# A graph layer on one core: SyncE fetches 20 row tiles instead of ten, and TensorE leaves four tiles out

### Which function is being tuned?

```python
def _L0_gnn_ref(x, edge_index, edge_attr, W1, b1, W2, b2):
    src = edge_index[0]
    dst = edge_index[1]
    msg = jax.nn.relu(x[src] + edge_attr)
    agg = jax.ops.segment_sum(msg, dst, num_segments=x.shape[0])
    h = x + agg
    h = jax.nn.relu(h @ W1 + b1)
    return h @ W2 + b2
...
h = jnp.maximum(_layernorm(x, axis=-1), 0.0)
x = x + _L0_gnn_ref(h, edge_index, edge_attr_64, L0_gnn_W1, L0_gnn_b1, L0_gnn_W2, L0_gnn_b2)
```

### What was edited?

SyncE fetches 20 row tiles, 28 rows behind each key load and 16 behind each edge load. The tiles fall into all four slots, so all four have the spare column that had been in two; in a chunk without a row tile the columns 1 to 13 are used. In 16 of the 20 chunks the row tile takes the place of one of GpSimd's gathers, as before; in the other four (every fifth, from the third on) it takes the place of one of TensorE's candidates tiles, and GpSimd keeps its nine. SyncE waits, before the first row of a tile, for the sum of the chunk that had the last row tile in that slot.

```diff
-PE_TILES = (4, 4, 4, 4)
-PE_FIRST = (4, 4, 4, 4)
...
+PE_MAX = 4
...
-ROW_SLOTS = (3, 1)
-ROWS_AT = (16, 6)
+ROWS_AT = (28, 16)
 ROWS_A_LOAD = 16
 ROW_TILES = (TURNS - 1) * PAIRS * sum(ROWS_AT) // P
-ROW_CHUNKS = [((-(-P * (k + 1) // sum(ROWS_AT)) - 1) // PAIRS + 1, ROW_SLOTS[k % 2]) for k in range(ROW_TILES)]
+
+
+def row_chunk(k):
+
+    half = -(-P * (k + 1) // sum(ROWS_AT)) - 1
+    return half // PAIRS + 1, half % PAIRS * PAIR + (k + 1) % PAIR
+
+
+ROW_CHUNKS = [row_chunk(k) for k in range(ROW_TILES)]
+PE_SPARED = ROW_CHUNKS[2::5]
...
 def pe_tiles(t, u):
-    return PE_FIRST[u] if t == 0 else PE_TILES[u]
+    return PE_MAX - int((t, u) in PE_SPARED)
...
+def row_before(k):
+
+    t, u = ROW_CHUNKS[k]
+    before = [turn for turn, slot in ROW_CHUNKS[:k] if slot == u]
+    return before[-1] * SLOTS + u if before else None
...
-        gath_wide = [sb(f"gath{u}", [P, TILES_PER_CHUNK + (u in ROW_SLOTS), D]) for u in range(SLOTS)]
+        gath_wide = [sb(f"gath{u}", [P, TILES_PER_CHUNK + 1, D]) for u in range(SLOTS)]
...
-            shift = int(u in ROW_SLOTS and not row_tiles(t, u))
+            shift = 1 - row_tiles(t, u)
             return gath_wide[u][:, shift:shift + TILES_PER_CHUNK, :]
...
+                    if p == 0 and row_before(k) is not None:
+
+                        sp.wait_ge(summed, row_before(k) + 1 + SLOTS)
```

More of the change, by code:

```diff
@@ L66 @@
 WEIGHT_LOADS = 9
-PE_TILES = (4, 4, 4, 4)
-PE_FIRST = (4, 4, 4, 4)
-PE_MAX = max(PE_TILES)
-PE_TURN = sum(PE_TILES)
+PE_MAX = 4
 END_LATE = 3
@@ L77 @@
 CHUNKS_FREE = 2
-CANDS_FREE = CHUNKS_FREE * PE_TILES[0]
-assert PE_FIRST[-1] == PE_TILES[-1] and PE_MAX >= max(PE_FIRST)
+CANDS_FREE = CHUNKS_FREE * PE_MAX
 CAND = GROUP
-ROW_SLOTS = (3, 1)
-ROWS_AT = (16, 6)
+ROWS_AT = (28, 16)
 ROWS_A_LOAD = 16
 ROW_TILES = (TURNS - 1) * PAIRS * sum(ROWS_AT) // P
-ROW_CHUNKS = [((-(-P * (k + 1) // sum(ROWS_AT)) - 1) // PAIRS + 1, ROW_SLOTS[k % 2]) for k in range(ROW_TILES)]
+def row_chunk(k):
[3 more added lines that the diff above has]
+PE_SPARED = ROW_CHUNKS[2::5]
+assert (TURNS - 1, SLOTS - 1) not in ROW_CHUNKS and len(set(ROW_CHUNKS)) == ROW_TILES
+assert len(PE_SPARED) % PE_MAX == 0
 KEY_BLOCKS = N_GROUPS
@@ L125, in rows_through @@
 def rows_through(t, u):
-    return P * (ROW_CHUNKS.index((t, u)) // 2 + 1)
+    return P * (sum(k <= t for k, slot in ROW_CHUNKS if slot == u))
+def row_before(k):
+    t, u = ROW_CHUNKS[k]
+    before = [turn for turn, slot in ROW_CHUNKS[:k] if slot == u]
+    return before[-1] * SLOTS + u if before else None
 def cand_bank(t, u, i):
@@ L316, in build @@
         row_at_made = sem("row_at_made")
-        rows_landed = [sem(f"rows_landed{s}") for s in ROW_SLOTS]
+        rows_landed = [sem(f"rows_landed{s}") for s in range(SLOTS)]
         edge_loaded = [sem(f"edge_loaded{h}") for h in range(PAIRS)]
@@ L489, in fetch_rows @@
                                      h_bytes[bass.ds(place, ROW_BYTES)].unsqueeze(0)
-                                     ).then_inc(rows_landed[k % 2], 16)
+                                     ).then_inc(rows_landed[ROW_CHUNKS[k][1]], 16)
                     rows = rows[n:]
@@ L985, in sum_edges @@
                 if row_tiles(t, u):
-                    dve.wait_ge(rows_landed[ROW_SLOTS.index(u)], 16 * rows_through(t, u))
+                    dve.wait_ge(rows_landed[u], 16 * rows_through(t, u))
                 nc.vector.tensor_tensor(edge_near if near(t, u) else edge_sum, slot_rows(t, u),
```

### Where does the old version spend its time?

The page is one execution under the profiler, slowest core; times in us unless marked ns, Lnnn a source line. Parts: engine busy times, 40 slices in busy tenths (PEclk is TensorE's granted clock), DMA queues, the critical chain, the costliest instruction groups (busy, mean ns, idle before and its releaser), DMA issues.

```text
span 1422.3 us, 24108 instructions
## 1 busy us (share of the span) xinstructions
PE 1382.7 (97%) x7837; PEld 712.9 (50%) x7837; DVE 1219.2 (86%) x1878; ACT 1083.1 (76%) x1180; POOL 1067.2 (75%) x1128
## 2 busy tenths in 40 slices
PE   4989999999999999999999999999999999999996
PEld 2544555555555555555555555555555555455553
DVE  7798988888888888888888888888888988888886
ACT  6986877787777777777877778777877777777772
POOL 7777777777777777777777777777777777777775
PEclk9999999999999999999999999999999999999998
DMA  7223223233232232332323323233232332323321
GB/s 237 59 58 89 81 72 93 62 93 85 67 93 76 79 91 61 93 86 69 93 62 91 89 66 93 59 93 88 67 94 59 93 89 65 91 61 93 91 56 27
DMA packets 68469, 116.00 MB, mean 82 GB/s; under 512 B 32162, under 2 KB 34492, under 8 KB 68340
## 3 DMA queue, kind: packets, MB, share of 16 engines
q1 hardware_dynamic: 31732, 75.95, 17.2%
q0 software_dynamic: 35600, 36.40, 13.2%
q10 hardware_dynamic: 1008, 2.06, 0.4%
HBM read 110.98 MB, written 3.34 MB: 80 GB/s over the span
## 4 chain that ended last, share of the span: by engine, by line
PE 81%; POOL 7%; DVE 4%; issue 3%; ACT 3%; DMA 1%; DVEq 0%; ACTq 0%; POOLq 0%
PE ps_cand L1234 77%; POOL gath L367 7%; PE ps L396 1%; ACT keyhot L726 1%; PE ps_cand L1213 1%; ACT keyhot L733 1%; DMA gath<-h_table,idx_all 1%; DVE parts L995 1%; DVE gath L947 1%; PE ps L432 1%; DVE picked L940 1%; ACT agg L697 0%; DVE ends L1005 0%; DVE ps_edge L988 0%; POOL xh L411 0%
## 5 line engine op out<-in xcount | busy, mean ns | idle before, releaser
L367 POOL DMA_INDIRECT gath<-h_table,idx_all x1106 | 1050.5, 950 | 337.2 <-issue 319.5
L1234 PE MATMUL ps_cand<-table_hi,keyhot 128*128 128x448 f16 x3444 | 1217.3, 353 | 9.5 <-ACT keyhot L733 6.9
L1234 PE MATMUL ps_cand<-table_lo,keyhot 128*128 128x448 f16 x3444 | 1215.7, 353 | 0.0
L726 ACT ACTIVATE keyhot<-key_pair,key_bias 128x512 f16<-128x512 f16 x861 | 539.7, 708 | 86.5 <-PE ps_cand L1234 86.5
L1234 PEld LDWEIGHTS ps_cand<-table_hi,keyhot 128*128 128x128 f16 x3444 | 336.9, 98 | 328.2 <-ACT keyhot L733 9.7
L1234 PEld LDWEIGHTS ps_cand<-table_lo,keyhot 128*128 128x128 f16 x3444 | 337.2, 98 | 306.7 <-issue 1.7
L733 ACT ACTIVATE keyhot<-keyhot,hot_bias 128x3584 f16<-128x3584 f16 x123 | 403.7, 3282 | 4.0
L940 DVE TENSOR_TENSOR picked<-ps_cand,cand_mask 128x448 f32<-128x448 f32 x496 | 306.3, 618 | 60.5 <-PE ps_cand L1234 57.9
L947 DVE TENSOR_REDUCE gath<-picked 128x64 f32<-128x448 f32 x496 | 303.8, 613 | 4.4
L995 DVE SCALAR_TENSOR_TENSOR parts<-ps_edge,side 128x832 f32<-128x832 f32 x242 | 235.4, 1015 | 0.0
L1005 DVE TENSOR_REDUCE ends<-parts 128x128 f32<-128x1664 f32 x122 | 228.9, 1876 | 0.0
(11 more groups left out here) (91 smaller groups left out, 179.2 us busy)
## 6 DMA issues: line engine op xcount, KB each, us to landing
edge_pair<-edges_t SPq DMA_DIRECT2D x62, 832.0 KB
gath<-h_table SPq DMA_DIRECT2D x1280, 0.2 KB
gath<-h_table,idx_all POOLq DMA_INDIRECT x1106, 2.4
key_pair<-key_table SPq DMA_DIRECT2D x61, 256.0 KB
h_table<-xh SPq DMA_DIRECT2D x7, 224.0 KB, 2.9
part_x<-x_t SPq DMA_DIRECT2D x29, 48.0 KB
out<-part_out SPq DMA_DIRECT2D x29, 48.0 KB
xh<-x_rows ACTq DMA_DIRECT2D x4, 224.0 KB, 4.5
```

Of the source, the lines that this page charges most:

```text
L367: nc.gpsimd.indirect_dma_start(out=rows[:, r, :], out_offset=None, in_=h_table, in_offset=bass.IndirectOffsetOnAxis(ap=idx[:, r:r + 1], ax ...
L726: last = nc.scalar.activation(keyhot[u % 2][:, a, 0:n], key[u][:, P * PE_MAX - n:], ACT.Abs, bias=key_bias[:, a:a + 1])
L1234: last = nc.tensor.matmul(bank[:, 0:D * CAND], keyhot[u % 2][:, a, i * P:(i + 1) * P], half[:, a, :, :].rearrange("p d b -> p (d b)"), sta ...
```

### How long did it take before?

| | before |
|---|---|
| time, median of 3 (lowest to highest) | 1427.78 us (1427.6 to 1428.41) |
| the profiled execution: its own time, its span | 1424.42 us, 1422.3 us |
| mean granted TensorE clock | 0.995 |
| busy share: TensorE, VectorE, ScalarE, GpSimd | 97%, 86%, 76%, 75% |
| chain that ended last: TensorE, GpSimd, VectorE, ScalarE | 81%, 7%, 4%, 3% |
| row transfers of SyncE | 1280, 0.2 KB each |
| GpSimd gathers | 1106 |

### Did it help?

New time over old: 0.9949, so faster.

| | before | changed |
|---|---|---|
| time, median of 6 each (lowest to highest) | 1427.69 us (1426.61 to 1428.41) | 1419.98 us (1418.97 to 1421.43) |
| ratio, 95% interval | | 0.9949 (0.9938 to 0.9959) |
| the profiled execution: its own time, its span | 1424.42 us, 1422.3 us | 1418.97 us, 1416.9 us |
| busy share: TensorE, VectorE, ScalarE, GpSimd | 97%, 86%, 76%, 75% | 97%, 85%, 76%, 75% |
| GpSimd gathers, row transfers of SyncE | 1106, 1280 | 1100, 2560 |

The kernel became 7.7 us faster. The profiled execution of the kernel before was 3.3 us shorter than the median of its timed runs, so these two traces differ by less (5.4 us of span) than the times do; a difference of 2 or 3 us is therefore read from the runs of the experiments, each of which was timed together with the kernel before, and not from these two.

A forecast was written before the change was run, and what follows sets the result against it. The prediction took GpSimd's row of gathers as the bound, with TensorE nearly as long. Six gathers fewer at 1.255 us save 7.5 us: 1427.8 - 7.5 = 1420.3 us, range 1416.5 to 1425.5 us.

The forecast's parts named there:

- GpSimd bounds the kernel, not TensorE, though TensorE is 97% busy: Turns of four chunks: GpSimd's gathers, 1.255 us each, need 44.8 us, TensorE 43.93 us, so GpSimd is slightly the slower.
- The sum: Whole kernel: 1427.8 us less 7.5 us for six gathers gives 1420.3 us; chance of faster 0.81.
- SyncE's 1280 more row transfers are hidden: SyncE's queue: 1280 more row transfers at 0.32 us each fit between its loads, any key-load delay hidden by ScalarE's lead.
- The forecast of 12.4 us for a key load's rows: SyncE's queue: 28 rows and two address waits take 12.4 us, fitting before the edge load 16.7 us after the key load.
- the forecast delay of the next key load: SyncE's queue: ten more rows behind the edge load put the next key load off by 3.2 us, hidden by ScalarE's lead.
- The strongest way to slower: Key loads: slack only up to 2.2 us, 1 us stall in each of 29 turns, 1449 us; slower had chance 0.08.
- TensorE stays the faster of the two: TensorE's candidates: four tiles fewer, 2.66 us each, 10.6 us in all, keep it ahead of GpSimd; only GpSimd's 7.5 us count.

The follow-up runs named there:

- a second set of runs: The changed kernel as it is, timed again on one chip beside the kernel before: 1416.94 us against 1424.56 us, ratio 0.9944.

### Why was the prediction right?

**The main cause.** The kernel became faster, 1427.69 to 1419.98 us, ratio 0.9949 (0.9938 to 0.9959), because GpSimd has six gathers fewer, 1100 for 1106. GpSimd issues its gathers one after another, 1.255 us from one to the next, and waits for another engine no longer than the ordinary gap of 0.3 us; the end of the kernel follows its last gather: 6 x 1.255 = 7.5 us were forecast, and 7.7 us and, in a second set of runs, 7.6 us were measured. From the trace of the kernel before to that of the changed kernel in the second set, the last gather started 7.1 us earlier (1409.23 to 1402.15) and the span was 7.2 us shorter (1422.3 to 1415.1). With the same six gathers taken from GpSimd and none of TensorE's tiles spared, the time fell by 6.8 of these 7.6 us (1424.56 to 1417.79).

**GpSimd bounds the kernel, not TensorE, though TensorE is 97% busy.** This step held. One reading behind it was wrong: the prediction took the gather at 1404.24 us for GpSimd's last, but that is the last in the chain that ended last, and four more start after it, up to 1409.23. The sum does not use that time. With TensorE relieved by 12 tiles, or 32 us of work, and GpSimd given two gathers more than before, the time rose by 2.3 us (1424.47 to 1426.73, ratio 1.0016, 1.0007 to 1.0026), and TensorE stood idle for 27.6 us between 200 and 1380 us, where it had been idle for 2.3. GpSimd's 75% busy share hides that it is never free: the share leaves out the 0.3 us of issue ahead of each gather.

**SyncE's 1280 more row transfers are hidden.** This held too. With the transfers made and their rows not used, the kernel took 1423.87 us against 1424.47 us (ratio 0.9996, 0.9987 to 1.0005). The forecast of 12.4 us for a key load's rows fits the trace (706.78 to 719.04, 12.3 us); the forecast delay of the next key load, 3.2 us, measured 2.5 us, and in the changed kernel no wait of ScalarE for a key load shows. The price is paid from SyncE's own slack: with the transfers made and their rows not used, its waits ahead of the edge loads fell from 599 to 199 us. The strongest way to slower was that the keys had only 2.2 us of slack and would stall ScalarE and then TensorE, at 29 us in all. It did not occur, though the key load came 2.5 us further behind: TensorE waited 6.5 us for its keys in the run with the rows not used, and 6.9 us in the kernel before.

**TensorE stays the faster of the two: right in the case forecast, but the slack was mis-sized.** The step set 43.93 us of TensorE against 44.8 us of GpSimd for a turn of four chunks, 0.9 us apart, which over 30 turns would leave TensorE some 26 us ahead. The runs show 6.7 us. With all ten new tiles taken from GpSimd and none from TensorE, ten gathers fewer gave 6.7 us in place of 12.5 (1424.47 to 1417.78), with TensorE busy for all of the 1180 us from 200 to 1380; with the change's six gathers and TensorE unspared the time was again 1417.79 us. So TensorE's own limit with its 496 tiles is 1417.8 us. A comparison of steady turns overstates its lead, because what TensorE loses outside them counts too. In the run with ten gathers fewer its candidates products run from 22.2 to 1400.4 us, which is 1378 us, where 31 turns of 43.93 us are 1362. The 16 us lie in the first three turns, which took 53.8, 48.8 and 45.6 us; between 22 and 200 us TensorE was busy for only 169 of 178 us, at a granted clock of 0.98, which is mostly the upper of its two levels, 2.4 GHz. How the rest divides stays open. What follows the last item differs as well: the span ends 15.8 us after that last product, and in the kernel before 13.1 us after the last gather. So of the 26 us some 7 are left.

**What the four spared tiles are worth.** The change also takes four tiles, 10.6 us of work, from TensorE, and the prediction counted none of it. Undone alone, the sparing was worth 0.85 us by the medians (1417.79 to 1416.94), and the runs of the two kernels overlap, so it is worth a microsecond or less. That fits the distance from TensorE's limit without the sparing, 1417.8 us, to GpSimd's, 1424.5 - 7.5 = 1417.0. The prediction did not know this distance. Without the sparing, six gathers were just as many as TensorE's limit let count; that the 7.5 us would have nearly come out even so (6.8 us were measured) is luck, and for a larger relief, like the ten gathers, the same sum is wrong by 5.8 us.

"DMA: Bandwidth & Descriptors" of the Trainium skill says, in the section "Issuing engines are not separate DMA queues", that starting DMAs from several engines saves only the time it takes an engine to start them, and that this is usually small relative to the DMA. Here the trace differs on the second half: that time, 1.25 us a gather on GpSimd, is not small beside the 2.4 us from a gather's issue to its landing, and it set the end of the kernel. Moving six tiles' worth of it to SyncE gave 7.6 us, though SyncE spends some 128 x 0.31 = 40 us on a tile (an estimate from its waits, which fell by 400 us for 1280 rows).

### What carries over to other kernels?

An engine's busy share says little where each instruction is followed by a fixed gap: ask whether the engine ever waits for another, and if it never does, count its instructions and multiply by the spacing. Before work is moved off the bound, find the limit of the next engine by its work over the whole run and not from a steady turn; here it lay 6.7 us below, so of ten removed gathers about five were worth their price and the rest nothing, as long as TensorE kept its tiles. An engine that mostly waits can take work at a far higher price per item (SyncE some 40 us for a tile, GpSimd 1.25 us), as long as what stands behind it in its queue is not needed sooner.

### What did the runs show of the hardware that was not expected?

Doubling SyncE's row transfers from 1280 to 2560 left the spacing of GpSimd's gathers at 1.255 us and their busy time at 950 ns. Between sets of runs the same kernel differed by 0.2%: the kernel before took 1427.69 us in one and 1424.5 us in two others, the changed kernel 1419.98 and 1416.94 us, and its gathers 952 ns in the first and 950 ns in the last. The ratios of changed to before, 0.9949 and 0.9944, agree.
